# Two heads in one 32-row slot of the products with V, context laid out by channels, and up weights issued ahead of down weights

### What does this kernel compute?

```python
def xattn(query, key, value, Wq, bq, Wk, bk, Wv, bv, Wo, bo):
    q = _split_heads(query @ Wq + bq)
    k = _split_heads(key @ Wk + bk)
    v = _split_heads(value @ Wv + bv)
    logits = einsum('bhqd,bhkd->bhqk', q, k) / sqrt(DEPTH)
    attn = softmax(logits, axis=-1)
    ctx = einsum('bhqk,bhkd->bhqd', attn, v)
    return merge_heads(ctx) @ Wo + bo

def ffn(x):                      # _swiglu(x, gu, dn) = (silu(g) * u) @ dn.T with g, u = halves of x @ gu.T
    out = _swiglu(x, shared_gate_up, shared_down)
    top_p, sel = top_k(softmax(x @ gate_weight.T), 2)
    top_p = top_p / (top_p.sum() + 1e-8)
    for e in range(8):
        out = out + weight_of(e) * _swiglu(x, experts_gate_up[e], experts_down[e])
    return out

x = x + xattn(_layernorm(x), ctx_1024, ctx_1024, ...)
x = x + ffn(_layernorm(x), ...)
```

### What does the change do?

Three things change. Heads 2i and 2i+1 now share one slot of 32 rows: V lies in memory as 16 columns of one head, 16 zeros, 16 columns of the other, and each product takes a window of 32 columns of it, so that the two heads' products add up in one slot, each filling its own half. Both batches of a pair then fill one bank, with one copy, four transposes and one normalisation for the pair in place of two, eight and two; the work is put in a new order and other banks around it. The context comes from DRAM already by channels, so its two transposes fall away, the keys are projected together with the transposes of x, and ScalarE's copy out of that bank has 256 columns in place of 496. In the expert stage the up weights of tile t+1 are issued ahead of the down weights of tile t.

```diff
--- before.py
+++ after.py
@@ -16,6 +16,7 @@
 HEADS, DEPTH = 16, 8
 GROUPS, IN_GROUP = 4, 4
 SLOT = 32
+HALF_SLOT = 16
 LOW_AT = 16
 BANK = 512
 EXPERTS, TOP = 8, 2
@@ -91,22 +92,23 @@
         down_shared = down_tile[1]
 
         x_in = [sb(f"x_in{n}", [P, 2, D]) for n in range(2)]
-        ctx_in = [sb(f"ctx_in{n}", [KEYS, 2, D]) for n in range(2)]
+        ctxT = [sb(f"ctxT{n}", [D, 2 * KEYS]) for n in range(2)]
...
         xn = [sb(f"xn{n}", [P, 2, D]) for n in range(2)]
         x_bo = [sb(f"x_bo{n}", [P, 2, D]) for n in range(2)]
-        xT = sb("xT", [D, 2 * P + 2 * KEYS])
+        xT = sb("xT", [D, 2 * P])
         q_masked = [sb(f"q_masked{n}", [D, 2, IN_GROUP, P]) for n in range(2)]
         kT = [sb(f"kT{n}", [D, 2 * KEYS]) for n in range(2)]
-        v_heads = [sb(f"v_heads{n}", [KEYS, 2, HEADS, SLOT]) for n in range(2)]
+
+        v_heads = [sb(f"v_heads{n}", [KEYS, 2, HEADS // 2, 3 * HALF_SLOT]) for n in range(2)]
         row_max = [sb(f"row_max{b}", [P, HEADS]) for b in range(2)]
         spread = [sb(f"spread{b}", [P, IN_GROUP * (P + 1)]) for b in range(2)]
         maxT = [sb(f"maxT{b}", [P, IN_GROUP * P], F32R) for b in range(2)]
         probsT = [sb(f"probsT{b}", [KEYS, HEADS * P]) for b in range(2)]
-        oT = [sb(f"oT{b}", [P, GROUPS * P]) for b in range(2)]
+        oT = sb("oT", [P, 2 * 2 * P])
         inv_sum = sb("inv_sum", [P, 2, HEADS])
         o = sb("o", [P, 2, HEADS, DEPTH])
         o_fullT = sb("o_fullT", [D, 2 * P])
@@ -155,12 +157,12 @@
         ring = [ctx.enter_context(nc.psum_tensor(f"ring{n}", [P, BANK], F32)) for n in range(3)]
         b_y = ctx.enter_context(nc.psum_tensor("b_y", [P, BANK], F32))
         score_bank = [scores[:, g * BANK:(g + 1) * BANK] for g in range(GROUPS)]
-        b_in, b_q, b_kv = ring[0], ring[2], ring[0]
-        b_pv, b_heads = (ring[1], ring[2]), (ring[1], ring[1])
-        b_full, b_wo = ring[0], ring[2]
-        b_max = (ring[0], ring[1])
-        b_x2, b_router = ring[0], ring[2]
-        b_gate_up = (ring[0], ring[2], ring[1], ring[1], ring[2], ring[1], ring[2], ring[0])
+        b_in_k, b_q, b_v = ring[0], ring[2], ring[0]
+        b_pv, b_heads = ring[1], ring[0]
+        b_full, b_wo = ring[2], ring[1]
+        b_max = (ring[2], ring[0])
+        b_x2, b_router = ring[2], ring[1]
+        b_gate_up = (ring[2], ring[1], ring[0], ring[0], ring[1], ring[0], ring[1], ring[2])
...
@@ -171,7 +173,7 @@
             "consts_loaded", "shared_loaded", "zeroed", "consts_ready", "minus_ones_ready", "bo_done", "bo_ready", "shared_high_done", "shared_low_done",
             "x_loaded0", "x_loaded1", "ctx_loaded0", "ctx_loaded1",
             "stats1_done", "aggr1_done", "var1_done", "rstd1_done", "xn_done", "x_bo_done",
-            "inT_done", "xT_ready", "q_done", "kv_done", "q_ready", "k_ready", "v_ready",
+            "in_k_done", "xT_ready", "q_done", "v_done", "q_ready", "k_ready", "v_ready",
...
@@ -185,6 +187,9 @@
             "up_loaded0", "up_loaded1", "down_loaded0", "down_loaded1", "x_split", "high_ready", "low_ready",
...
+        def slots(p):
+            return v_heads[p][:].rearrange("k b h (s c) -> k (b h) s c", c=HALF_SLOT)
+
         pieces = [slice(n * PIECE_B, min((n + 1) * PIECE_B, GATE_UP)) for n in range(4)]
 
         def pairs_of(eng, body):
@@ -205,7 +210,7 @@
                 sp.dma_start(x_in[p][:], t["x"][bass.ds(n * 2, 2), :, :].rearrange("b p d -> p b d")).then_inc(s[f"x_loaded{p}"], 16)
 
             def load_ctx(n, p):
-                sp.dma_start(ctx_in[p][:], t["ctx"][bass.ds(n * 2, 2), :, :].rearrange("b p d -> p b d")).then_inc(s[f"ctx_loaded{p}"], 16)
+                sp.dma_start(ctxT[p][:], t["ctxT"][bass.ds(n, 1), :, :].rearrange("n d k -> (n d) k")).then_inc(s[f"ctx_loaded{p}"], 16)
 
...
@@ -224,7 +229,7 @@
                 first, two_left = number == 0, number is None or number < PAIRS - 2
                 if two_left:
 
-                    sp.wait_ge(s["inT_done"], n + 1)
+                    sp.wait_ge(s["v_done"], n + 1)
                     load_ctx(n + 2, p)
                     sp.wait_ge(s["xn_done"], n + 1)
                     sp.wait_ge(s["x_bo_done"], n + 1)
@@ -291,21 +296,24 @@
             for slot in range(UNROLL):
                 load_rows(0, slot, True)
             store_last(PAIRS - 1)
+            load_up(0, 2)
             load_down(0, 1, True)
             for slot in range(2, UNROLL):
-                load_up(0, slot)
+                load_up((slot + 1) // UNROLL, (slot + 1) % UNROLL)
                 load_down(0, slot)
 
-            def tile_loads(turn, slot):
+            def tile_loads(turn, slot, last=False):
+
                 load_rows(turn, slot)
-                load_up(turn, slot)
+                if not last:
+                    load_up(turn + (slot + 1) // UNROLL, (slot + 1) % UNROLL)
                 load_down(turn, slot)
 
...
@@ -423,18 +431,18 @@
             act.wait_ge(s["consts_loaded"], 16 * N_CONSTS)
 
             def xT_out(n):
-                act.wait_ge(s["inT_done"], n + 1)
-                act.activation(xT[:], b_in[:, 0:2 * P + 2 * KEYS], ACT.Copy).then_inc(s["xT_ready"], 1)
+                act.wait_ge(s["in_k_done"], n + 1)
+                act.activation(xT[:], b_in_k[:, 0:2 * P], ACT.Copy).then_inc(s["xT_ready"], 1)
 
             def k_out(n, p):
 
-                act.wait_ge(s["kv_done"], n + 1)
-                act.activation(kT[p][:], b_kv[:, 2 * D:2 * D + 2 * KEYS], ACT.Identity, bias=bk).then_inc(s["k_ready"], 1)
+                act.wait_ge(s["in_k_done"], n + 1)
+                act.activation(kT[p][:], b_in_k[:, 2 * P:2 * P + 2 * KEYS], ACT.Identity, bias=bk).then_inc(s["k_ready"], 1)
 
             def v_out(n, p):
-                act.wait_ge(s["kv_done"], n + 1)
-                act.activation(v_heads[p][:, :, :, 0:DEPTH].rearrange("k b h e -> k (b h) e"),
-                               b_kv[0:KEYS, 0:2 * D].rearrange("k (h e) -> k h e", e=DEPTH), ACT.Copy).then_inc(s["v_ready"], 1)
+                act.wait_ge(s["v_done"], n + 1)
+                act.activation(slots(p)[:, :, 0:3:2, 0:DEPTH], b_v[0:KEYS, 0:2 * D].rearrange("k (n s e) -> k n s e", s=2, e=DEPTH),
+                               ACT.Copy).then_inc(s["v_ready"], 1)
 
...
@@ -448,9 +456,9 @@
                 act.activation(probsT[b][:, columns_], scores[0:KEYS, columns_], ACT.Exp, scale=DEPTH ** -0.5)\
                    .then_inc(s["probsT_ready"], 1)
 
-            def oT_out(n, b):
-                act.wait_ge(s["pv_done"], 2 * n + b + 1)
-                act.activation(oT[b][:], b_pv[b][:], ACT.Copy).then_inc(s["oT_ready"], 1)
+            def oT_out(n):
+                act.wait_ge(s["pv_done"], 2 * n + 2)
+                act.activation(oT[:], b_pv[:], ACT.Copy).then_inc(s["oT_ready"], 1)
 
...
@@ -501,14 +509,13 @@
                 exps(n, 0, 1)
                 if not last:
                     xT_out(n + 1)
-                oT_out(n, 0)
+                    k_out(n + 1, 1 - p)
                 exps(n, 1, 0)
                 exps(n, 1, 1)
                 if not last:
-                    k_out(n + 1, 1 - p)
                     v_out(n + 1, 1 - p)
+                oT_out(n)
                 act.activation(table_cue[:], minus_half[:, 0:1], ACT.Silu)
-                oT_out(n, 1)
                 if not first:
                     silu_of(n - 1, 0)
                     silu_of(n - 1, 1)
@@ -619,12 +626,15 @@
                                   banks[:, :, 0:IN_GROUP * KEYS].rearrange("p g (j k) -> p g j k", k=KEYS),
                                   AX.X, ALU.max).then_inc(s["max_done"], 1)
 
-            def normalise(n, b):
-                dve.wait_ge(s["heads_done"], 2 * n + b + 1)
-                by_head = b_heads[b][:].rearrange("p (h e) -> p h e", e=SLOT)
-                dve.reciprocal(inv_sum[:, b, :].unsqueeze(2), by_head[:, :, DEPTH:DEPTH + 1]).then_inc(s["inv_sum_done"], 1)
-                dve.wait_ge(s["inv_sum_done"], 2 * n + b + 1)
-                dve.tensor_tensor(o[:, b, :, :], by_head[:, :, 0:DEPTH], inv_sum[:, b, :].unsqueeze(2).broadcast_to([P, HEADS, DEPTH]),
+            def normalise(n):
+
+                dve.wait_ge(s["heads_done"], n + 1)
+                by_head = b_heads[:].rearrange("p (h e) -> p h e", e=HALF_SLOT)
+                dve.reciprocal(inv_sum[:].rearrange("p b h -> p (b h)").unsqueeze(2), by_head[:, :, DEPTH:DEPTH + 1])\
+                   .then_inc(s["inv_sum_done"], 1)
+                dve.wait_ge(s["inv_sum_done"], n + 1)
+                dve.tensor_tensor(o[:].rearrange("p b h e -> p (b h) e"), by_head[:, :, 0:DEPTH],
+                                  inv_sum[:].rearrange("p b h -> p (b h)").unsqueeze(2).broadcast_to([P, 2 * HEADS, DEPTH]),
                                   ALU.mult).then_inc(s["o_ready"], 1)
 
...
@@ -759,7 +769,6 @@
                     q_out(n + 1, 1 - p)
                 if not first:
                     router_rows(n - 1)
-                normalise(n, 0)
                 if last:
```

(132 more changed lines are left out.)

### What does the profiler show before the change?

The page is one execution under the profiler, slowest core; times in us unless marked ns, Lnnn a source line. Parts: engine busy times, 40 slices in busy tenths (PEclk is TensorE's granted clock), DMA queues, the critical chain, the costliest instruction groups (busy, mean ns, idle before and its releaser), DMA issues.

```text
span 1437.6 us, 42385 instructions
## 1 busy us (share of the span) xinstructions
PE 1368.7 (95%) x14379; PEld 1255.0 (87%) x14379; DVE 995.2 (69%) x2981; ACT 843.6 (59%) x1826; POOL 497.5 (35%) x695
## 2 busy tenths in 40 slices
PE   5799999999999999999988999999999999999997
PEld 3688888888888888888777999999999999999997
DVE  4677777777777777777655666666666666666674
ACT  3576665766657666576554555555555555555553
POOL 1233433334343343433321333333333333333333
PEclk9999999999999999999998999999999999999999
DMA  4210100101101011010044766666667666666763
GB/s 142 38 33 24 37 29 26 31 24 36 29 26 31 24 36 29 26 32 23 22 77 142 196 194 185 183 193 192 186 191 196 195 195 184 185 190 180 194 192 81
DMA packets 97026, 151.77 MB, mean 106 GB/s; under 512 B 9568, under 2 KB 76256, under 8 KB 96992
## 3 DMA queue, kind: packets, MB, share of 16 engines
q1 hardware_dynamic: 72448, 133.48, 30.3%
q0 software_dynamic: 24544, 17.84, 8.0%
HBM read 126.07 MB, written 25.21 MB: 105 GB/s over the span
## 4 chain that ended last, share of the span: by engine, by line
PE 64%; DVE 10%; issue 8%; ACT 6%; DMA 6%; SPq 2%; POOL 1%; DVEq 0%; ACTq 0%; POOLq 0%
PE scores L906 28%; PE ring L906 13%; PE b_y L1028 11%; PE ring L1028 8%; DMA up_raw<-in_up_all 5%; DVE q_masked L610 3%; ACT probsT L448 2%; DVE hiddenT L725 2%; PE ring L945 2%; ACT L533 1%; PE ring L1155 1%; ACT silu L480 1%; DVE row_max L618 1%; PE ring L989 1%; ACT up_high L494 1%
## 5 line engine op out<-in xcount | busy, mean ns | idle before, releaser
L410 POOL DMA_INDIRECT out_rows<-weighted,rows_in x142 | 220.8, 1555 | 455.3 <-DVE weighted L874 413.2
L906 PE MATMUL scores<-x_high,up_high 128*128 128x256 f32 (+1 forms) x1080 | 352.4, 326 | 1.0 <-DVE x_low L862 1.0
L1028 PE MATMUL b_y<-down_tile,hiddenT 128*128 128x128 f32 x1904 | 300.1, 280 | 12.2 <-DVE hiddenT L725 11.2
L906 PE MATMUL scores<-x_high,up_low 128*128 128x256 f32 (+1 forms) x1080 | 303.7, 281 | 0.0
L906 PE MATMUL scores<-x_low,up_high 128*128 128x256 f32 (+1 forms) x1080 | 303.1, 281 | 0.0
L564 ACT ACTIVATE silu<-scores 128x256 f32<-128x256 f32 x497 | 189.4, 381 | 176.5 <-PE scores L906 174.7
L725 DVE TENSOR_TENSOR hiddenT<-scores,silu 128x256 f32<-128x256 f32 x504 | 211.3, 420 | 118.0 <-ACT silu L564 115.4
L1028 PEld LDWEIGHTS b_y<-down_tile,hiddenT 128*128 128x128 f32 x1904 | 252.6, 191 | 36.3 <-DVE hiddenT L725 17.9
L744 DVE TENSOR_TENSOR up_low<-up_raw,up_high 128x476 fp32r<-128x476 f32 (+1 forms) x284 | 183.4, 647 | 74.3 <-ACT up_high L494 72.1
L906 PEld LDWEIGHTS scores<-x_high,up_high 128*128 128x128 f32 (+1 forms) x1080 | 204.4, 189 | 1.4 <-issue 1.4
L906 PEld LDWEIGHTS scores<-x_low,up_high 128*128 128x128 f32 (+1 forms) x1080 | 205.1, 190 | 0.0
(11 more groups left out here) (145 smaller groups left out, 2350.6 us busy)
## 6 DMA issues: line engine op xcount, KB each, us to landing
up_raw<-in_up_all SPq DMA_DIRECT2D x72, 949.0 KB, 5.3
down_tile<-in_down_all SPq DMA_DIRECT2D x72, 512.0 KB, 3.3
rows_in<-routed_rows SPq DMA_DIRECT2D x71, 130.0 KB, 2.8
x_in<-in_x SPq DMA_DIRECT2D x32, 128.0 KB, 2.4
out_rows<-out_tile SPq DMA_DIRECT2D x32, 128.0 KB, 1.8
ctx_in<-in_ctx SPq DMA_DIRECT2D x32, 120.0 KB, 2.3
out_rows<-weighted,rows_in POOLq DMA_INDIRECT x142, 4.3
routed_rows<-shape_consts SPq DMA_DIRECT2D x8, 260.0 KB, 6.2
```

What stands on the lines that cost most here:

```text
L410: pool.indirect_dma_start(out[:, :], bass.IndirectOffsetOnAxis(rows_in[slot][:, h, AT_TOKEN:].bitcast(I32), 0), weighted[slot % 2][:, h, : ...
L906: return pe.matmul(o_, l_, r_, start=start, stop=stop)
L1028: last = pe.matmul(to[:, h * D:(h + 1) * D], hidden_[:, h * P:(h + 1) * P], down[:, step * D:(step + 1) * D], start=step == 0 and h == 0, ...
```

### How fast was the old version?

| what | value |
|---|---|
| time, median of 3 runs | 1439.08 us (1437.07 to 1439.51) |
| the profiled execution's own time | 1439.47 us |
| its span | 1437.6 us |
| busy: PE, PEld | 1368.7 us (95%), 1255.0 us (87%) |
| busy: DVE, ACT, POOL | 995.2 us (69%), 843.6 us (59%), 497.5 us (35%) |
| granted TensorE clock, mean | 0.992 |
| chain that ended last, by engine | PE 64%, DVE 10%, issue 8%, ACT 6%, DMA 6% |
| up weights, 949 KB each | 72 transfers, 5.3 us from issue to landing |
| down weights, 512 KB each | 72 transfers, 3.3 us from issue to landing |

### What was predicted before the run?

The prediction took TensorE to bound the attention stage (627.9 of 650 us busy), with TensorE busy 562.2 of 570 us in the expert stage. It summed 1439 - 25 (attention) - 4 (expert stage and border) = 1410 us, range 1401 to 1422.

### Did it help?

The kernel now needs 2.3% less time.

The changed kernel takes 1405.18 us, median of 4 runs (1404.45 to 1406.72), against 1439.3 us for the kernel before in the same comparison: a ratio of 0.9766, with a 95% interval of 0.975 to 0.9783, or 34 us less.

A forecast was written before the change was run, and what follows sets the result against it.

The forecast's parts named there:

- 0.8 us a pair: Attention stage: sum of removed transposes and shorter waits per pair, over 31 pairs 25 us.
- TensorE bounds the attention stage: Attention stage: TensorE busy 627.9 of 650 us, so instructions leaving its stream shorten the stage; other engines mainly loosen waits.
- The context's transposes: Attention stage, per pair: the context's two transposes go; the next block starts 0.30 us after theirs.
- the block of four on the attention output: Attention stage, per pair: one of two blocks of four transposes goes, worth 0.35 us by distance to its successor.
- The shorter waits: Attention stage, per pair: another bank in place of the one held up, and earlier exponentials, counted as 0.15 us.
- the masked queries: Second half of the products with V: their bank waited 0.19 us on VectorE's masked queries; now another bank does.
- the earlier exponentials: Attention stage: ScalarE loses one copy of 512 columns and half of another, so exponentials start earlier; within the 0.15 us.
- The way to the other side: Attention stage: tighter exponentials and late normalisation add 1 us a pair, 31 us against 29 gained, 1443 us; slower 0.03.
- The expert stage gives 4 us, at most about 8: Expert stage and border between stages: earlier up weights give 4 us; expert-stage limit about 8 us.
- The cap: Expert stage: TensorE busy 562.2 of 570 us, so earlier up weights give back at most about 8 us.
- The path: Expert stage: late split of the next weights makes VectorE's hidden values late; 7 waits with a sum of 6.3 us.

### Why was the prediction right, and which of its steps were not?

The forecast was 1410 us from 1439, by 0.8 us a pair in the attention stage (25 us) and 4 us in the expert stage; measured were 1405.18 us. **The main cause of the gain is TensorE's shorter pair: 22.42 us before, 21.59 after, over 31 pairs 25.7 us; with the attention stage's changes alone the kernel took 25.1 us less. The rest is the up weights issued ahead of the down weights: alone they gave 9.4 us.** The two parts add up to the whole 34 us.

- *TensorE bounds the attention stage, so what leaves its stream shortens it.* Right for one of the two stretches of a pair, and there lies the gain. Between the transposes of the first batch's maxima and the next ranking (the small products from which the row numbers of the routed rows are made) 0.76 of the 0.83 us were gained, with 0.64 us of removed instructions. Four transposes put back in this stretch cost their full 0.44 us a pair (16 us in all), two transposes of x put back 0.22 us. In the other stretch, from the ranking to the maxima, a pair gained only 0.07 us, and four more transposes of the attention output there cost nothing. There the bound had passed to GpSimd's split of the maxima, which stood behind four scatters of about 1 us, and the transposes of o, the normalised attention output, took in 0.30 us of the four, since they waited for the normalisation.
- *The context's transposes are worth 0.30 us, the block of four on the attention output 0.35 us.* The block was worth 0.44. The context gave 0.20 net: the keys' product, which had shared a block with the queries', now stands alone and takes 0.50 us, while the other block shrank by only 0.40.
- *The shorter waits are worth 0.15 us.* The text names two, 0.19 us for the masked queries and the earlier exponentials, but its sum of 0.8 has room for 0.15 in all. Undersized: the first shrank by 0.26 and the second by 0.13. The reason given for the second, a lighter ScalarE, isn't borne out: with 1.2 us a pair of copies put back on ScalarE the products with V behind those exponentials took no longer. Which part of the new order on TensorE gave the 0.13 wasn't tested.
- *What the sum left out.* Three terms. The hidden value of the shared expert, moved ahead of a score maximum on VectorE, took away 0.51 us. The single normalisation, which comes later, gave back 0.24; the wait for GpSimd gave back 0.43. That the 0.51 comes from the hidden value's move and the 0.24 from the normalisation is read from the order of the rows; neither was moved alone. The removed instructions are 0.64 of the 0.83 us, shorter waits 0.90, new waits 0.67 and all else 0.04 against it. The wait for GpSimd isn't independent of the savings: in this stretch whatever TensorE saves turns into waiting. That the pair came out at 0.83 against 0.8 is partly luck, since GpSimd's split, of which the sum took no account, let TensorE go on 8.47 us behind the ranking, almost where it had been before, at 8.54.
- *The way to the other side* was the single normalisation at 1 us a pair. It was real, but a quarter of that. The larger new wait was on GpSimd, which the prediction hadn't looked at; it is busy for only 35% of the span.
- *The expert stage gives 4 us, at most about 8.* Undersized: 9.4 us by the order of loads alone. The cap came from TensorE's idle time between 770 and 1340 us, 7.8 us, and half of it was then taken, with no row to say which half. The nine delays behind late up weights came to 8.3 us together as TensorE's idle time; by the distances between tiles the profiled execution with only the loads reordered gained 13.3 us and lost 2.8 ahead of the first tile. The path was right but not complete: the split of the next tile's weights stood ahead of this tile's Silu in ScalarE's queue and ahead of its hidden value in VectorE's. And the weights were late since SyncE issued them 8.5 us after their buffer was free, behind down weights that waited for a buffer of their own; with the new order it was 0.8 us. With the up weights issued ahead of the rows in place of behind them, so 1.3 us earlier but still behind the down weights, nothing was gained: 1445.45 us against 1437.61.
- *Why GpSimd came to bind.* In the kernel before the queries were projected 1.8 us ahead of the ranking, after the change 0.97 us. VectorE masks the queries before it makes row numbers of the ranks, so the row numbers, and the scatters behind them, came later against TensorE: GpSimd's first scatter began 2.2 us behind the ranking before and 3.0 after. Before, the split maxima were ready 0.9 us ahead of TensorE; after, TensorE waited 0.39. With one of the four scatters put behind that split the changed kernel took 1389.38 us, 16 us less again, and the share of GpSimd in the chain that ended last fell from 9% to 1%. That shows GpSimd's queue as the bound. That the later queries are what delayed it is read from the rows and wasn't tested alone.

### What carries over to other kernels?

Count removed instructions at full price only where the engine doesn't wait behind them before the loop closes: ask for each shared point which queue would be next to bind, and look at engines of low busy share too, as GpSimd with 35% bound this loop through the order of its queue. A cost that vanishes when it is put back can have been taken in by another wait: look in the trace where it went before you call it free. In the queue that issues loads, a load that has to wait for its buffer holds back every load behind it: put ahead of it the one whose buffer is free sooner, as here the up weights of the next tile ahead of the down weights. In a queue that is worked off in order, put the short step that another engine needs ahead of the last long one that nobody needs yet.

### What did the runs show of the hardware?

A scatter of routed rows held GpSimd for 0.95 to 1.09 us, a single one of the 128 for 1.23, and 0.30 us passed until the next, so four of them closed its queue for 4.9 us. The Trainium skill, "DMA: Bandwidth & Descriptors", in its section on the anatomy of one DMA on the GpSimd path, puts most of a transfer's fixed 2 us into its completion and about 50 ns into dispatch; no run here shows the dispatch by itself. The time for which each scatter kept other work out of GpSimd's queue was the 0.95 us or more.

In all ten profiles GpSimd had one gap of 3.15 to 3.20 us between the first two scatters of a pair, near the end of the loop over pairs (up to 668.75 us in the changed kernel). What fills it the profile doesn't show. Before, TensorE waited 1.95 us behind it; after, 3.19 us, and there its clock fell to half (start:end, length, busy us by engine, then the granted clock as the mean of the stretch, which stands third from the right):

```profile
668.00:670.00 2.00, 1.66 (x38) 1.35 (x36) 1.78 (x7) 0.09 (x1) 0.96 (x1) 1.00 0.00 0
670.00:672.00 2.00, 0.00 (x0) 0.00 (x0) 0.88 (x1) 0.00 (x0) 1.68 (x2) 0.92 0.20 67
672.00:674.00 2.00, 1.16 (x6) 1.16 (x7) 0.00 (x0) 0.01 (x1) 1.61 (x5) 0.50 0.10 33
674.00:676.00 2.00, 2.00 (x11) 2.00 (x11) 0.31 (x1) 0.98 (x2) 0.00 (x0) 0.50 0.00 0
676.00:678.00 2.00, 2.00 (x11) 2.00 (x11) 0.81 (x4) 0.39 (x1) 0.00 (x0) 0.50 0.00 0
678.00:680.00 2.00, 2.00 (x17) 2.00 (x16) 1.50 (x3) 0.98 (x3) 0.47 (x3) 0.87 0.00 0
680.00:682.00 2.00, 2.00 (x20) 2.00 (x18) 1.27 (x3) 1.49 (x4) 1.75 (x5) 1.00 0.00 0
```

TensorE stood idle for 3.19 us, came back at 0.50, which is 1.2 of its 2.4 GHz, and 11 matmuls passed in 2 us against 20 once the clock was back at 1.00. That pair took 26.9 us in place of 21.6. With the attention changes alone the same wait of 3.19 us left the clock at 1.00, and the pair took 24.4 us. In the kernel before the corresponding pair took 24.5 us in place of 22.4. So this pair cost the changed kernel's profiled execution 5.3 us and the other 2.1, and the 3.3 us between them are most of why the profiled gain up to the tables was 21.4 us and not 25.7. Over the ten profiles the clock fell in six, behind waits of 1.82 to 3.19 us, and stayed at 1.00 in four, behind waits of 1.95 to 3.19 us; the length of the wait alone doesn't decide it. The Trainium skill, "TensorE: Matmul & The Clock Gate", Part 1, gives the gate just these two levels and has it fall when TensorE has been idle; the rows agree on the levels and on the six falls, each behind an idle stretch.
